# Sums over products in groups of eight tiles, three tiles behind, with a shorter ring of x

### Which function is being tuned?

```python
e = stack([tbl_f[ids[:, f]] for f in range(32)], axis=1)      # 1024 x 32 x 64
rows, cols = triu_indices(32, k=1)                            # 496 pairs
pij = einsum('bpe,dpe,bpd->bp', e[:, rows], kernel, e[:, cols])
h = concatenate([pij @ W.T + b, dense_ctx], axis=1)           # 256 + 16 columns
h = maximum(h @ W_top1 + b_top1, 0)                           # 512
h = maximum(h @ W_top2 + b_top2, 0)                           # 256
y = h @ W_top3                                                # 1
```

### What was edited?

The sums are taken in groups of eight product tiles (seven at the end of a pass), and the sums of a group come behind the third product tile after the group's last. `prod` gets 12 buffers in place of 8, `xt` holds 512 rows in place of 1024 (passes 2 and 3 write over passes 0 and 1), `mixed` gets a second buffer. At a change between products and sums at most one event is placed ahead of the sums and one behind, and the model that places them is given other numbers.

```diff
+XT_AT = (0, 256, 0, 256)
+XT_AFTER = (None, None, 0, 1)
+XT_ROWS = 512
...
 TBUFS = 3
-PRODS = 8
+PRODS = 12
...
-BURST = 4
...
+GROUP = 8
+LAG = TBUFS
...
+def groups():
     out = []
...
+    for _, members in itertools.groupby(range(NM), quarter_of):
+        members = list(members)
+        n = -(-len(members) // GROUP)
+        cuts = [len(members) * k // n for k in range(n + 1)]
+        out += [members[a:b] for a, b in zip(cuts, cuts[1:])]
     return out
...
+SUMS_BEHIND = {members[-1] + LAG: g for g, members in enumerate(GROUPS) if members[-1] + LAG < NM}
...
-    lead, each = 3.5, 0.93
+    lead, each = 6.0, 1.25
...
+    for i in range(NM):
+        while e < len(EVENTS) and e <= EVENT_OF[needs(i)]:
+            before.setdefault(i, []).append(e)
+            now = max(now, due(e)) + 1.5
+            e += 1
+        now += 0.86
+        if i in SUMS_BEHIND:
+            if e < len(EVENTS) and due(e) <= now and free(e, i):
+                pre.setdefault(i, []).append(e)
+                now += 0.6
                 e += 1
...
+            now += 0.43 * len(GROUPS[SUMS_BEHIND[i]]) + 0.28
+            if e < len(EVENTS) and due(e) <= now and free(e, i):
+                post.setdefault(i, []).append(e)
+                now += 0.6
+                e += 1
...
-        xt = sb("xt", [P, BLOCKS, BATCH])
+        xt = sb("xt", [P, BLOCKS, XT_ROWS])
...
-        mixed = sb("mixed", [P, 2, 2, 512])
+        mixed = sb("mixed", [P, 2, 2, 2, max(PASS_ROWS)])
...
-            for n, burst in enumerate(BURSTS):
-                for i in burst:
-                    for e in EVENTS_BEFORE.get(i, ()):
-                        event(e)
-                    products(i)
-                for e in EVENTS_BEHIND.get(n, ()):
+            for i in range(NM):
+                for e in EVENTS_BEFORE.get(i, ()):
                     event(e)
-                if n == 1:
-                    pe.wait_ge(sel_in_sb, 16)
-                if n:
-                    sum_over_e(n - 1)
+                products(i)
+                for e in EVENTS_PRE.get(i, ()):
+                    event(e)
+                if i in SUMS_BEHIND:
+                    if SUMS_BEHIND[i] == 0:
+                        pe.wait_ge(sel_in_sb, 16)
+                    sum_over_e(SUMS_BEHIND[i])
+                for e in EVENTS_POST.get(i, ()):
+                    event(e)
...
                 if i >= PRODS:
-                    dve.wait_ge(summed, BURST_OF[i - PRODS] + 1)
+                    dve.wait_ge(summed, GROUP_OF[i - PRODS] + 1)
...
+                    if XT_AFTER[p] is not None:
+                        act.wait_ge(prod_ready, last_macro(XT_AFTER[p]) + 1)
```

More of the change, by code:

```diff
@@ L1 @@
+import itertools
 import numpy as np
@@ L60, with quarter_of @@
 TBUFS = 3
-PRODS = 8
+PRODS = 12
 QUARTERS = 4
 Q_STEPS = 32
-BURST = 4
-def bursts():
-    out = []
[L72 to L76, removed]
-    return out
[L80 to L93, removed]
+GROUP = 8
+LAG = TBUFS
+def quarter_of(i):
+    p, s, _ = MACROS[i]
+    return p, s // Q_STEPS
+def groups():
+    out = []
+    for _, members in itertools.groupby(range(NM), quarter_of):
[3 more added lines that the diff above has]
+        out += [members[a:b] for a, b in zip(cuts, cuts[1:])]
+    return out
+GROUPS = groups()
+GROUP_OF = {i: g for g, members in enumerate(GROUPS) for i in members}
+QUARTER_END = [g for g, members in enumerate(GROUPS)
+               if g + 1 == len(GROUPS) or quarter_of(members[0]) != quarter_of(GROUPS[g + 1][0])]
+SUMS_BEHIND = {members[-1] + LAG: g for g, members in enumerate(GROUPS) if members[-1] + LAG < NM}
+assert len(SUMS_BEHIND) == len(GROUPS) - 1
+assert max(map(len, GROUPS)) + LAG <= PRODS
 def pij_row(s, h, half):
@@ L135, with last_macro @@
 FOLDED = max(e for e, (kind, _) in enumerate(EVENTS) if kind != "x") + 1
+def last_macro(p):
+    return max(i for i in range(NM) if MACROS[i][0] == p)
 def event_places():
-    lead, each = 3.5, 0.93
+    lead, each = 6.0, 1.25
     lands, at = [], lead
@@ L144, in event_places, with free @@
         lands.append(at)
-    before, behind, e, now = {}, {}, 0, 0.0
+    before, pre, post, e, now = {}, {}, {}, 0, 8.0
     def due(e):
         return lands[EVENTS[e][1][-1]] if EVENTS[e][0] == "x" else 0
-    for n, burst in enumerate(BURSTS):
-        for i in burst:
-            while e < len(EVENTS) and e <= EVENT_OF[needs(i)]:
-                before.setdefault(i, []).append(e)
-                now = max(now, due(e)) + 0.6
-                e += 1
[L156 to L163, removed]
+    def free(e, i):
+        p = None if EVENTS[e][0] != "x" else XT_AFTER[EVENTS[e][1][0] // BLOCKS]
+        return p is None or last_macro(p) < i
+    for i in range(NM):
[8 more added lines that the diff above has]
+                now += 0.6
+                e += 1
+            now += 0.43 * len(GROUPS[SUMS_BEHIND[i]]) + 0.28
[3 more added lines that the diff above has]
+                e += 1
     assert e == len(EVENTS)
-    return before, behind
-EVENTS_BEFORE, EVENTS_BEHIND = event_places()
+    return before, pre, post
+EVENTS_BEFORE, EVENTS_PRE, EVENTS_POST = event_places()
 PLACE = {e: i for i, es in EVENTS_BEFORE.items() for e in es}
-PLACE |= {e: BURSTS[n][-1] + 1 for n, es in EVENTS_BEHIND.items() for e in es}
+PLACE |= {e: i + 1 for at in (EVENTS_PRE, EVENTS_POST) for i, es in at.items() for e in es}
 MIX_USES = []
@@ L180 @@
 for n, (p, w, first, _) in enumerate(MIX_USES):
-    at = max(first - 6, PLACE[EVENT_OF[p * BLOCKS + 4 * w + 3]], MIX_USES[n - 1][3] + 1 if n else 0)
+    at = max(first - 6, PLACE[EVENT_OF[p * BLOCKS + 4 * w + 3]], MIX_USES[n - 2][3] + 1 if n > 1 else 0)
     assert at <= first
@@ L346, in products, with sum_over_e @@
                                        kres[64 * h:64 * h + 64, (first + s) * P:(first + s + 1) * P],
-                                       xt[64 * h:64 * h + 64, centre // 2, PASS_AT[p]:PASS_AT[p] + rows],
+                                       xt[64 * h:64 * h + 64, centre // 2, XT_AT[p]:XT_AT[p] + rows],
                                        start=True, stop=True)
                 mm.then_inc(t_ready, 1)
-            def sum_over_e(n):
-                p, q = burst_quarter(n)
+            def sum_over_e(g):
+                p, q = quarter_of(GROUPS[g][0])
                 rows = PASS_ROWS[p]
-                if n and burst_quarter(n - 1) != (p, q):
+                if g and quarter_of(GROUPS[g - 1][0]) != (p, q):
                     pe.wait_ge(pij_ready, p * QUARTERS + q)
-                pe.wait_ge(prod_ready, BURSTS[n][-1] + 1)
-                for i in BURSTS[n]:
+                pe.wait_ge(prod_ready, GROUPS[g][-1] + 1)
+                for i in GROUPS[g]:
                     _, first, k = MACROS[i]
@@ L361, in sum_over_e @@
                         for h in range(2):
-                            g = 2 * ((first + s) % 2) + h
-                            mm = pe.matmul(acc[32 * g:32 * g + 32, 0:rows], sel[:, 30 - 2 * c:62 - 2 * c],
+                            col = 2 * ((first + s) % 2) + h
+                            mm = pe.matmul(acc[32 * col:32 * col + 32, 0:rows], sel[:, 30 - 2 * c:62 - 2 * c],
                                            prod[:, i % PRODS, h, s * rows:(s + 1) * rows],
@@ L402, in _ @@
             first_layer(0, 1)
-            sum_over_e(len(BURSTS) - 1)
+            sum_over_e(len(GROUPS) - 1)
             for m in range(2, 4):
@@ L427, in factors @@
                 kind, m, _, _, _ = STEPS[first + s]
-                rows = slice(PASS_AT[p], PASS_AT[p] + PASS_ROWS[p])
+                rows = slice(XT_AT[p], XT_AT[p] + PASS_ROWS[p])
                 if kind == "R":
@@ L432, in factors @@
                     return xt[:, 4 * m:4 * m + 8, rows].rearrange("p (s h o) n -> p h s o n", s=2, h=2)[:, :, :, 0, :]
-                return mixed[:, :, :, 0:PASS_ROWS[p]]
+                return mixed[:, (4 * p + m) % 2, :, :, 0:PASS_ROWS[p]]
             def multiply(i):
@@ L465, in store @@
                     p, n, k = what[0] // BLOCKS, what[0] % BLOCKS, len(what)
-                    last = copy(xt[:, n:n + k, PASS_AT[p]:PASS_AT[p] + PASS_ROWS[p]],
+                    if XT_AFTER[p] is not None:
+                        act.wait_ge(prod_ready, last_macro(XT_AFTER[p]) + 1)
+                    last = copy(xt[:, n:n + k, XT_AT[p]:XT_AT[p] + PASS_ROWS[p]],
                                 tp[:, 0:k * PASS_ROWS[p]].rearrange("p (k n) -> p k n", k=k))
@@ L477, in mix @@
                 p, w, _, _ = MIX_USES[n]
-                if n:
-                    act.wait_ge(prod_ready, MIX_USES[n - 1][3] + 1)
+                if n > 1:
+                    act.wait_ge(prod_ready, MIX_USES[n - 2][3] + 1)
                 act.wait_ge(tp_stored, EVENT_OF[p * BLOCKS + 4 * w + 3] + 1)
-                rows = slice(PASS_AT[p], PASS_AT[p] + PASS_ROWS[p])
+                rows = slice(XT_AT[p], XT_AT[p] + PASS_ROWS[p])
                 a, c, e, g = (xt[:, 4 * w + i, rows] for i in range(4))
```

(32 more changed lines are left out.)

### What did one profiled run look like?

How to read it: one execution, slowest core, us unless ns; L and a number is a source line. 1 busy time by engine, 2 the same in 40 slices (tenths; PEclk the granted TensorE clock), 3 DMA queues, 4 the chain that set the end, 5 groups by cost and what they waited for, 6 DMA issues and landing times.

```text
span 451.4 us, 9601 instructions
## 1 busy us (share of the span) xinstructions
PE 423.1 (94%) x4232; PEld 283.1 (63%) x4232; DVE 287.1 (64%) x248; ACT 88.1 (20%) x185; POOL 242.5 (54%) x260
## 2 busy tenths in 40 slices
PE   0648999999999999999999999999999999999997
PEld 0215576777767777777677777776777777764442
DVE  0023657887768888777788777777877888860000
ACT  1131310300404101203033103031333000302122
POOL 5777777777777777777777777777500000000000
PEclk9987999999999999999999999999999999999999
DMA  8981111111111111111111111111100000000000
GB/s 267 391 289 27 28 31 28 28 28 28 28 28 29 28 28 28 29 28 28 28 29 29 27 28 28 28 28 27 24 1 1 1 4 1 1 1 2 0 0 0
DMA packets 13099, 19.05 MB, mean 42 GB/s; under 512 B 6193, under 2 KB 6897, under 8 KB 13058
## 3 DMA queue, kind: packets, MB, share of 16 engines
q0 software_dynamic: 8192, 8.40, 9.1%
q1 hardware_dynamic: 4866, 10.04, 6.2%
HBM read 18.42 MB, written 0.00 MB: 41 GB/s over the span
## 4 chain that ended last, share of the span: by engine, by line
PE 91%; POOL 5%; issue 2%; DMA 1%; ACT 1%; ACTq 0%
PE t_ps L345 50%; PE acc L363 26%; PE t_ps L389 9%; POOL gathered L298 5%; PE tp L315 4%; PE tp L320 1%; DMA idx<-ids_dram 1%; DMA gathered<-tbl_dram,idx 1%; PE tp L325 0%; PE t_ps L418 0%; ACT xt L459 0%; ACTq L192 0%; ACT kres L459 0%
## 5 line engine op out<-in xcount | busy, mean ns | idle before, releaser
L449 DVE TENSOR_TENSOR prod<-t_ps,xt 128x1024 f32<-128x1024 f32 x232 | 269.3, 1218 | 113.4 <-PE t_ps L345 113.4
L298 POOL DMA_INDIRECT gathered<-tbl_dram,idx x256 | 242.3, 947 | 81.0 <-issue 77.2
L345 PE MATMUL t_ps<-xt,kres 64*128 64x256 f32 x1984 | 234.7, 385 | 3.9 <-ACT xt L459 3.2
L345 PEld LDWEIGHTS t_ps<-xt,kres 64*128 64x128 f32 x1984 | 187.5, 188 | 50.9 <-issue 21.3
L363 PE MATMUL acc<-prod,sel 128*32 128x256 f32 x1984 | 120.4, 382 | 0.0
L363 PEld LDWEIGHTS acc<-prod,sel 128*32 128x32 f32 x1984 | 58.0, 109 | 49.0 <-issue 9.5
L459 ACT ACTIVATE xt<-tp 128x512 f32<-128x512 f32 (+1 forms) x34 | 19.5, 572 | 195.3 <-PE tp L315 195.3
L459 ACT ACTIVATE mixed<-xt 64x256 f32<-64x256 f32 (+1 forms) x112 | 49.9, 445 | 20.9 <-DVE prod L449 19.7
L315 PE MATMUL tp<-ident,gathered 128*128 128x128 f32 x128 | 22.6, 296 | 20.5 <-DMA gathered<-tbl_dram,idx 19.2
L315 PEld LDWEIGHTS tp<-ident,gathered 128*128 128x128 f32 x128 | 13.7, 144 | 34.2 <-issue 27.9
L389 PE MATMUL t_ps<-pij,w_eff 128*128 128x512 f32 x64 | 28.0, 596 | 0.0
(11 more groups left out here) (10 smaller groups left out, 7.6 us busy)
## 6 DMA issues: line engine op xcount, KB each, us to landing
kres<-kres_dram SPq DMA_DIRECT2D x9, 768.0 KB, 13.8
gathered<-tbl_dram,idx POOLq DMA_INDIRECT x256, 2.4
pij<-w_pair_dram SPq DMA_DIRECT2D x1, 512.0 KB, 4.6
pij<-w_dram SPq DMA_DIRECT2D x1, 512.0 KB, 4.7
kres<-kres_dram SPq DMA_DIRECT2D x2, 256.0 KB, 4.9
kres<-kres_dram SPq DMA_DIRECT2D x1, 512.0 KB, 5.7
w_sb<-w_dram SPq DMA_DIRECT2D x1, 512.0 KB
pij<-dense_t_dram SPq DMA_DIRECT2D x16, 4.0 KB
```

What stands on the lines that cost most here:

```text
L298: pool.indirect_dma_start(out=gathered[b % GSLOTS][:, t, DIM * half:DIM * (half + 1)], out_offset=None, in_=tables[f], in_offset=bass.Indi ...
L345: mm = pe.matmul(t_ps[:, i % TBUFS, h, s * rows:(s + 1) * rows], kres[64 * h:64 * h + 64, (first + s) * P:(first + s + 1) * P], xt[64 * h: ...
L449: last = nc.vector.tensor_tensor(to[:, :, s:s + at, :], t[:, :, s:s + at, :], factors(i, s, at), ALU.mult)
```

### What were the times without the change?

| | |
|---|---|
| time, median of 3 runs | 453.58 us (452.92 to 453.6) |
| profiled execution: time, span | 453.23 us, 451.4 us |
| busy TensorE / VectorE / GpSimd / ScalarE | 423.1 / 287.1 / 242.5 / 88.1 us |
| VectorE multiplies with `xt` (L449) | 232, 1218 ns each |
| TensorE waits for gathered rows (L315) | 19.2 us, 4 times, 13.2 us the longest |
| TensorE busy of 20 to 40, 40 to 60, 60 to 120, 120 to 220 us | 11.58, 18.58, 59.31, 100.00 us |

### What happened to the run time?

The edit cost 3.4% of the run time.

The changed kernel takes 469.19 us (median of 4 runs, 468.48 to 469.56) against 453.59 us before (the median with a fourth run): a ratio of 1.0343, 95% interval 1.0324 to 1.0361, slower by 15.6 us. The profiled execution has a span of 467.8 us (451.4 before).

The account below looks back on a forecast made before the run. TensorE was taken to bound the kernel behind the first 60 us; 3.5 passes, each losing some 2.9 us to waits net of saved changes, add 10 us. Predicted: 462.5 us, 455 to 469 in 8 of 10 cases.

Parts of the forecast that it names:

- the changes between products and sums: On TensorE: about 32 of 64 pairs of changes go, which alone would give back some 10 us.
- rows of eight would wait and rows of four not: Product tiles come every 0.86 us, multiplies every 1.13 us; four fit three product buffers, the eighth needs the fifth multiplied.
- TensorE bounds the kernel behind the first 60 us: TensorE has no idle row there and alternates products and sums, 5.51 us a burst.
- The products behind the last wait: End of a row of eight: the eighth tile takes 0.86 us after 7.0 us, then sums 3.6 us, 11.45 in all.
- the tail and the hand-over: Between the fifth multiply and the eighth product tile in a row of eight: about 0.15 us.
- the two changes of a burst: Products to sums and back on TensorE: about 0.07 + 0.14 us plus what the first product hides, some 0.3 us.
- the 3.5 passes of the prediction: The passes that TensorE bounds, each six groups of eight and two of seven, losing some 2.9 us; 10 us together.
- The rings, the second mixed buffer and the event places: Product ring, x ring and second mixed buffer remove waits that hardly show; later event places may move the first 60 us.
- the microsecond or two that the prediction allowed: First 60 us, where TensorE waits for gathers: later event places may move it by that much either way.
- The way to the other side, 444 us: TensorE runs eight products without a wait, only the changes go, ending near 444 us; faster was given 0.20.

### Why the prediction had the direction and missed the size

**The main cause.** The kernel became slower, from 453.59 to 469.19 us, because eight product tiles in a row outrun VectorE. TensorE fills a tile in 0.86 us, VectorE multiplies one in 1.13 us, and there are three tile buffers; from the fifth tile of a row on, TensorE has to wait until a multiply has freed a buffer. A row of eight takes 8.05 us to its sums in the changed kernel. With VectorE multiplying only half of each tile's columns (0.69 us a tile) and TensorE's work the same it takes 7.10 us, and the whole kernel 442.26 us. The waits thus cost 26.9 us. Added up row by row, the two timelines say the same: 22 rows of eight lose 0.95 us each (five of them 1.03) and seven rows of seven 0.68 to 0.77, 26 us in all. With the bursts of four of the kernel before, halved multiplies change nothing (453.78 us), so the gain without waits, from 64 to 32 rows of products and as many of sums, is 11.5 us. That +26.9 - 11.5 = +15.4 us comes near the measured 15.6 is no check of its own, since the 442.26 us stand in both terms. The timelines alone give +26 for the waits and, by the next paragraph, -10.9 for the changes, 15 us.

**That the changes between products and sums would give back some 10 us: right.** The timelines put a pair of changes at 0.34 us (0.205 us over 0.8625 us a tile in a row of products, 0.137 us over 0.432 us a tile in a row of sums), 32 of them at 10.9 us; the runs say 11.5 us. The Trainium skill, "TensorEngine Tiling (Array Packing)", Key Properties, says that a change of tiling mode drains TensorE; by that rule, products (64 rows of the array) and sums (32 columns) pay at every change. The traces agree in that every pair of changes costs 0.34 us, but no run here tells the mode from other costs of a change.

**That rows of eight would wait and rows of four not: right.** Rows of two and of four took 1.93 and 3.65 us to their sums, exactly the 0.205 us and 0.8625 us a tile of products that never wait. With groups of five and six tiles, rows of five took 4.66 to 4.75 us and rows of six 5.79, against 4.52 and 5.38 us, so the waits begin with the fifth tile. That kernel took 457.98 us, which a cost growing evenly with the size of a group would give as well; it is the rows that show the threshold. That TensorE bounds the kernel behind the first 60 us held too, although its timeline before has one idle row there, 0.69 us in front of 75.22 us.

**The products behind the last wait: the step that failed.** The prediction put the period of eight tiles at 11.45 us; it is 11.64. It counted 1.18 us to the first multiply, five multiplies at 1.13 us, 0.15 us for the tail and the hand-over, then 0.86 us for the eighth tile, then the sums. Up to the hand-over it was right: the weight loads of the eighth tile begin 6.98 us after the row, as counted, since a multiply ends 0.085 us beyond its pace of 1.13 us and the load follows some 0.06 us later. The 0.86 us was the term that was too small: from these loads to the sums the trace has 1.07 us. About half of the missing 0.21 us lies in the tile's first matmuls, which start with their own load and last 480 ns in place of 376; in a row that never waits only the first tile has that. The other half is the change from products to sums at the end of the row: such a row spends 0.205 us beyond its tiles, 0.10 of it at the first matmuls and the rest at the end. The prediction had priced the two changes of a burst at some 0.3 us, but its sum for a group holds only the 0.14 us on the side of the sums. That the first matmuls last longer because their load could not run ahead was read from the timelines and not tried alone.

With 1.07 us in its place a group of eight loses 0.61 us and not 0.42, one of seven 0.33 and not 0.15 (6.92 + 3.16 against 9.75 us), a pass 4.3 us and not 2.9, and the 3.5 passes of the prediction 15 us and not 10, near the measured 15.6. Another 1 us of the miss is the forecast's own: 453.6 and 10 make 463.6, and it said 462.5 without giving a reason. The result, 469.19 us, lies just above its range of 455 to 469.

**The rings, the second mixed buffer and the event places: rightly left out of the sum.** With groups of four and all of these kept, the kernel took 452.55 us, a ratio of 0.9994 (0.9967 to 1.0021) to the kernel before. Whether the start, where TensorE waits for gathered rows, moved by the microsecond or two that the prediction allowed is not shown: at the start single profiles differ by as much, 134.54 and 135.53 us to the second pass with bursts of four and whole or halved multiplies.

**The way to the other side, 444 us, was what happens without the wait**: 442.26 us with halved multiplies. It needed a faster VectorE or, as far as the code says, more product buffers; the change brought neither, and more buffers were not tried. The longer ring behind the multiply does not help, because the wait is for the buffer ahead of it. The Trainium skill, "Perfetto Trace Analysis", Optimization Strategy, says that the same gap repeating on the engine that should be saturated can mean too little room for the next tile; the trace agrees, with 79 waits of the product loads of at most 0.4 us each, 27.4 us in all, though here the gap shows at the loads and not between the matmuls.

### What carries over to other kernels?

When two kinds of work alternate on one engine and another engine consumes one kind, the length of a row is bounded by the buffers between them: work out at which tile the faster producer meets the slower consumer, and lengthen rows up to there, not on the averages (in the changed kernel VectorE was busy 61% of the time and still set the pace within a row). Price what follows the last wait to its end: the hand-over, the restart of the producer, which costs more than a tile in the middle of a row, and the change to the other kind of work. To learn what a change would bring without its new wait, shrink the consumer's work and time both kernels.

### What did the runs show of the hardware that was not expected?

A product buffer's release costs TensorE more than the signal: some 0.06 us from the multiply's end to the weight load, then first matmuls of 480 ns in place of 376, a cost that otherwise only the first tile of a row has. Busy time hides such waits: TensorE's went up by 14.6 us for the same matmuls, and of its records only the weight loads name VectorE. A wait in that list need not cost anything either: 7.8 us of waits for VectorE stood at the product loads of the kernel before, and halving the multiplies left its time at 453.78 us and the loads idle as long.
